# Zeros written from 96 partitions, best logits found while normalising, whole turns rounded by ScalarE, the first expert's matrices loaded side by side

### What does this kernel compute?

```python
# attention of layer 0, per token and channel
key_phase = tanh(key @ Wkp.T + bkp) * phase_scale
bound = value * cos(key_phase), value * sin(key_phase)
retrieved = cumsum_in_chunks_of_64(bound) . (cos(query_phase), sin(query_phase))
out = x + layernorm(retrieved / sqrt(dim)) @ Wo.T + bo
# experts of layer 0
top_k_logits, expert_indices = top_k(logits, 2)
buf = zeros((E, expert_capacity, C)); expert_inputs = buf.at[expert, pos].add(x)
o = silu((x @ w_c_fc) * (x @ w_gate)) @ w_c_proj
```

### What does the change do?

The zeros are written by 41 transfers of 96 partitions, not by 32 of 123; each partition still gives five rows, 5120 bytes. The two searches for the best logits move from the routing into the normalising, four tiles at a time. In the attention, the number of whole turns was found and subtracted by two instructions of VectorE; now ScalarE adds the rounding constant, and one instruction of VectorE takes it off again and subtracts, which gives the negative of the angle, so the sine's scale changes its sign. The first expert's three matrices are loaded into places of their own, not one after another into one place; ScalarE takes their high parts, VectorE the low ones. The second layer's routing keeps its own searches.

```diff
-                share = rows0 // 32
-                part = share // ZERO_ROWS
-                for n in range(32):
+                part = 96
+                share = part * ZERO_ROWS
+                for n in range(rows0 // share):
...
+                def find_best(it):
+                    dve.wait_ge(logit.sem, logit.at(it.g))
+                    for t in tiles(it):
+                        i = v.max(best[:, t, :], logits[:, t, :])
+                    i.then_inc(bests.sem, 1)
+
+                def find_which(it):
+                    dve.wait_ge(bests.sem, bests.at(it.g))
+                    for t in tiles(it):
+                        v.max_index(which[:, t, :], best[:, t, :], logits[:, t, :])
+
+                for stage in (norm, centred, logit, bests):
                     stage.open(dve)
                 dve.wait_ge(consts, 32)
-                unrolled(4, ITEMS, (0, measure), (1, centre), (3, keep))
+                unrolled(6, ITEMS, (0, measure), (1, centre), (3, keep), (4, find_best), (5, find_which))
...
-                    dve.wait_ge(scaled.sem, scaled.at(it.g))
-                    dve.wait_ge(angles.sem, angles.at(it.g - 1))
+
+                    dve.wait_ge(rounded.sem, rounded.at(it.g))
                     lane = ph[it.g % PH]
-                    v.tensor_scalar(turns[:], lane[:], ROUND, ROUND, ALU.add, ALU.subtract).then_inc(angles.sem, 1)
-                    dve.wait_ge(angles.sem, angles.at(it.g, 1))
-                    v.tensor_tensor(lane[:], lane[:], turns[:], ALU.subtract).then_inc(angles.sem, 1)
+                    v.scalar_tensor_tensor(out=lane[:], in0=turns[:], scalar=ROUND, in1=lane[:], op0=ALU.subtract, op1=ALU.subtract).then_inc(angles.sem, 1)
...
+                def whole_turns(it):
+                    act.wait_ge(scaled.sem, scaled.at(it.g))
+                    act.wait_ge(angles.sem, angles.at(it.g - 1))
+                    a.activation(turns[:], ph[it.g % PH][:], ACT.Identity, bias=rounder[:, 0:1], scale=1.0).then_inc(rounded.sem, 1)
...
-                    a.activation(to[:, :, 1, :], lane[:], ACT.Sin, scale=FULL_TURN).then_inc(sines.sem, 1)
+                    a.activation(to[:, :, 1, :], lane[:], ACT.Sin, scale=-FULL_TURN).then_inc(sines.sem, 1)
...
-                unrolled(DEPTH, ITEMS, (1, x_high), (2, tanh), (8, z_first), (8, residual), (4, two_sines))
+                act.wait_ge(made, 5)
+                unrolled(DEPTH, ITEMS, (1, x_high), (2, tanh), (3, whole_turns), (8, z_first), (8, residual), (4, two_sines))
...
-                for t in range(NT):
-                    done(v.max(best[:, t, :], logits[:, t, :]))
-                settle()
-                for t in range(NT):
-                    done(v.max_index(which[:, t, :], best[:, t, :], logits[:, t, :]))
-                settle()
+                if not found:
+                    for t in range(NT):
+                        done(v.max(best[:, t, :], logits[:, t, :]))
+                    settle()
...
+        def staged(n):
+
+            if n == 2:
+                half = KD * H0 // 2
+                return [(slice(i * half, (i + 1) * half), out[i][:].rearrange("p t d -> p (t d)")) for i in range(2)]
+            return [(slice(0, KD * H0), (raw, raw_gate)[n][:])]
...
+                for n in range(3):
+                    dve.wait_ge(first_high, n + 1)
+                    for c, place in staged(n):
+                        i = v.tensor_tensor(wt[1][0][:, n, c], place, wt[0][0][:, n, c].bitcast(F32), ALU.subtract)
+                    i.then_inc(first_split, 1)
+                dve.wait_ge(first_split, 3)
+                dve.sem_inc(w_high, 3)
                 dve.wait_ge(consts, 32)
-                for n in range(3):
-                    dve.wait_ge(first_loaded, 16 * n + 16)
-                    v.tensor_copy(wt[0][0][:, n, :], raw[:]).then_inc(w_high, 1)
-                    dve.wait_ge(w_high, n + 1)
-                    v.tensor_tensor(wt[1][0][:, n, :], raw[:], wt[0][0][:, n, :].bitcast(F32), ALU.subtract).then_inc(first_split, 1)
...
-                for n in range(3):
-                    if n:
-                        act.wait_ge(first_split, n)
-                    act.dma_start(raw_as(n), weight(0, n)).then_inc(first_loaded, 16)
+                act.dma_start(raw_as(0), weight(0, 0)).then_inc(first_loaded[0], 16)
+                act.dma_start(raw_gate[:].rearrange("p (k h) -> p k h", h=H0), weight(0, 1)).then_inc(first_loaded[1], 16)
+                for n in range(2):
+                    act.dma_start(out[n][:], weight(0, 2)[:, n * SUB:(n + 1) * SUB, :]).then_inc(first_loaded[2], 16)
                 for stage in (x_high, gated, silu):
                     stage.open(act)
+                for n in range(3):
+                    act.wait_ge(first_loaded[n], 16 if n < 2 else 32)
+                    for c, place in staged(n):
+                        i = a.activation(wt[0][0][:, n, c], place, ACT.Copy)
+                    i.then_inc(first_high, 1)
+                act.wait_ge(consts, 32)
```

More of the change, by code:

```diff
@@ L250, in on_tensor, with normalise_l0 @@
         i.then_inc(self.product, 1)
-def normalise_l0(nc, env, x, xn, mv, std1, logits, buf0, rows0, zeros, zeroed, router_w, rb_rows, first, attn_w, cols0, bo_rows):
+def normalise_l0(nc, env, x, xn, mv, std1, logits, best, which, buf0, rows0, zeros, zeroed, router_w, rb_rows, first, attn_w, cols0, bo_rows):
     TILES = 4
@@ L277, in normalise_l0 @@
         turned, kept = Steps(sem("turned"), 1), Steps(sem("kept"), 1)
-        routed, logit = Steps(sem("routed"), 1), Steps(sem("logit"), 1)
+        routed, logit, bests = Steps(sem("routed"), 1), Steps(sem("logit"), 1), Steps(sem("bests"), 1)
         tail = sem("tail")
@@ L344, in keep @@
                                     rb[:].unsqueeze(1).to_broadcast([P, TILES, 8]), ALU.add).then_inc(logit.sem, 1)
-                for stage in (norm, centred, logit):
+                def find_best(it):
[8 more added lines that the diff above has]
+                for stage in (norm, centred, logit, bests):
                     stage.open(dve)
                 dve.wait_ge(consts, 32)
-                unrolled(4, ITEMS, (0, measure), (1, centre), (3, keep))
+                unrolled(6, ITEMS, (0, measure), (1, centre), (3, keep), (4, find_best), (5, find_which))
                 dve.wait_ge(root.sem, root.at(ITEMS - 1))
@@ L405, in attend_l0 @@
         many = lambda n, c, s, d=F32: [sb(f"{n}{i}", s, d) for i in range(c)]
-        half_pi, tri = sb("half_pi", [P, 1]), sb("tri", [P, P])
+        half_pi, rounder, tri = sb("half_pi", [P, 1]), sb("rounder", [P, 1]), sb("tri", [P, P])
         xt = [many("xt_hi", XT, [P, KD, R], F32R), many("xt_lo", XT, [P, KD, R], F32R)]
@@ L424, in attend_l0 @@
         phased, tanhs, scaled = Steps(sem("phased"), 1), Steps(sem("tanhs"), 1), Steps(sem("scaled"), 1)
-        angles, sines = Steps(sem("angles"), 2), Steps(sem("sines"), 3)
+        rounded, angles, sines = Steps(sem("rounded"), 1), Steps(sem("angles"), 1), Steps(sem("sines"), 3)
         valued, bounds, summed = Steps(sem("valued"), 1), Steps(sem("bounds"), 1), Steps(sem("summed"), 1)
@@ L458, in _ @@
                 p.memset(half_pi[:], HALF_PI).then_inc(made, 1)
+                p.memset(rounder[:], ROUND).then_inc(made, 1)
                 p.memset(tri[:], 1.0).then_inc(made, 1)
-                pool.wait_ge(made, 2)
+                pool.wait_ge(made, 3)
                 p.affine_select(out=tri[:], in_=tri[:], compare_op=ALU.is_ge, fill=0.0, base=0,
                                 pattern=[[1, P]], channel_multiplier=-1).then_inc(made, 1)
-                pool.wait_ge(made, 3)
+                pool.wait_ge(made, 4)
                 p.memset(tri[0:CHUNK, CHUNK:P], 0.0).then_inc(made, 1)
@@ L482, in send @@
                     if it.g == 0:
-                        pool.wait_ge(zeroed, 16 * 32)
+                        pool.wait_ge(zeroed, 16 * (E0 * ROWS0 // (96 * ZERO_ROWS)))
                         Carrier.carry(pool)
@@ L600, in two_sines @@
                         sine(it.g)
-                for stage in (high, tanhs, z_high, base, sines):
+                for stage in (high, tanhs, rounded, z_high, base, sines):
                     stage.open(act)
-                act.wait_ge(made, 4)
-                unrolled(DEPTH, ITEMS, (1, x_high), (2, tanh), (8, z_first), (8, residual), (4, two_sines))
+                act.wait_ge(made, 5)
+                unrolled(DEPTH, ITEMS, (1, x_high), (2, tanh), (3, whole_turns), (8, z_first), (8, residual), (4, two_sines))
             @block.tensor
@@ L609, in _ @@
                 t_ = nc.tensor
-                pe.wait_ge(made, 4)
+                pe.wait_ge(made, 5)
                 def turn_x(it):
@@ L675, with route @@
 BF16 = mybir.dt.bfloat16
-def route(nc, env, name, logits, experts, choices, segments, cap, expert_rows, trash, picks, beside=None):
+def route(nc, env, name, logits, experts, choices, segments, cap, expert_rows, trash, picks, beside=None, found=None):
```

(25 more changed lines are left out.)

### What does the profiler show before the change?

The page is one execution under the profiler, slowest core; times in us unless marked ns, Lnnn a source line. Parts: engine busy times, 40 slices in busy tenths (PEclk is TensorE's granted clock), DMA queues, the critical chain, the costliest instruction groups (busy, mean ns, idle before and its releaser), DMA issues. The chain is left out here.

```text
span 4475.2 us, 69573 instructions
## 1 busy us (share of the span) xinstructions
PE 3674.4 (82%) x20878; PEld 3011.3 (67%) x20880; DVE 2477.6 (55%) x4973; ACT 1678.5 (38%) x2977; POOL 1983.0 (44%) x1754
## 2 busy tenths in 40 slices
PE   7038895999999999999654399999978859999998
PEld 7025664888888888888543277777767746777776
DVE  4037994333333333333377577777753347777776
ACT  1016662322233322233110355555533335555553
POOL 1028882333334333332486154444536634445444
PEclk9989997999999999999755699999989979999999
DMA  4122332111111111110286122222125521111111
GB/s 148 80 68 79 94 97 79 56 37 47 57 42 50 47 38 56 45 44 27 81 252 202 50 64 66 66 66 66 57 73 158 168 92 49 55 54 53 56 51 34
DMA packets 220449, 336.06 MB, mean 75 GB/s; under 512 B 24816, under 2 KB 162800, under 8 KB 220096
## 3 DMA queue, kind: packets, MB, share of 16 engines
q1 hardware_dynamic: 200208, 279.74, 19.5%
q0 software_dynamic: 18432, 50.36, 3.7%
q10 hardware_dynamic: 1584, 3.15, 0.2%
HBM read 187.98 MB, written 145.16 MB: 74 GB/s over the span
## 5 line engine op out<-in xcount | busy, mean ns | idle before, releaser
L1081 POOL TENSOR_TENSOR m_ht_lo<-m_act,m_ht_hi 128x492 fp32r<-128x492 f32 x320 | 399.0, 1247 | 938.7 <-DVE m_ht_hi L1033 938.7
L1117 ACT ACTIVATE m_gate<-m_pG,m_gate_bias 128x492 f32<-128x492 f32 x320 | 215.3, 673 | 985.6 <-PE m_pG L1160 955.4
L1039 DVE SCALAR_TENSOR_TENSOR m_prod<-m_pH,m_cols,m_gate 128x492 f32<-128x492 f32 x320 | 233.6, 730 | 581.9 <-ACT m_gate L1117 455.5
L1175 PE MATMUL m_pO<-m_w_hi,m_ht_hi 128*123 128x256 f32 x1280 | 370.6, 290 | 48.7 <-POOL m_ht_lo L1081 47.3
L1175 PE MATMUL m_pO<-m_w_hi,m_ht_lo 128*123 128x256 f32 x1280 | 359.7, 281 | 0.0
L1175 PE MATMUL m_pO<-m_w_lo,m_ht_hi 128*123 128x256 f32 x1280 | 359.4, 281 | 0.0
L1858 POOL TENSOR_TENSOR mb_seg_hi<-mb_da_hi,mb_upto 128x1024 fp32r<-128x1024 f32 x64 | 120.8, 1888 | 410.7 <-DVE mb_yz L1964 367.0
L1858 POOL TENSOR_TENSOR mf_seg_hi<-mf_da_hi,mf_upto 128x1024 fp32r<-128x1024 f32 x64 | 120.8, 1888 | 400.3 <-DVE mf_yz L1964 358.7
L1175 PEld LDWEIGHTS m_pO<-m_w_hi,m_ht_hi 128*123 128x123 f32 x1280 | 235.8, 184 | 65.6 <-POOL m_ht_lo L1081 63.7
L1160 PE MATMUL m_pH<-m_xt_hi,m_w_hi 128*128 128x492 f32 x640 | 246.9, 386 | 23.2 <-issue 23.2
L1160 PE MATMUL m_pG<-m_xt_lo,m_w_hi 128*128 128x492 f32 x640 | 251.6, 393 | 0.0
(11 more groups left out here) (447 smaller groups left out, 10876.3 us busy)
## 6 DMA issues: line engine op xcount, KB each, us to landing
m_raw<-in_w_experts SPq DMA_DIRECT2D x32, 768.0 KB, 4.8
dram_buf<-zeros SPq DMA_DIRECT2D x32, 615.0 KB
m_x_in<-dram_buf SPq DMA_DIRECT2D x40, 492.0 KB
dram_out<-m_out SPq DMA_DIRECT2D x40, 492.0 KB
dram_xt<-c_xt SPq DMA_DIRECT2D x64, 256.0 KB, 3.0
mf_xt<-dram_xt SPq DMA_DIRECT2D x64, 256.0 KB
mb_xt<-dram_xt SPq DMA_DIRECT2D x64, 256.0 KB
dram_buf<-zeros SPq DMA_DIRECT2D x32, 320.0 KB
```

Source lines behind the costliest of these rows:

```text
L1039: v.scalar_tensor_tensor(out=prod[hc % 2][:], in0=pH[hc % 2][:], scalar=cols[:, 0, bass.ds(e, 1), hc:hc + 1].rearrange("p o c -> p (o c)") ...
L1081: p.tensor_tensor(ht[1][:, hc, :], act_f[hc % 2][:], ht[0][:, hc, :].bitcast(F32), ALU.subtract).then_inc(h_low.sem, 1)
L1117: a.activation(gate[hc % 2][:], pG[hc % 2][:], ACT.Identity, bias=gate_bias[u][:, hc:hc + 1]).then_inc(gated.sem, 1)
L1175: last = t_.matmul(pO[half][0:GP, t, :], ht[a][:, hc, sub * GP:(sub + 1) * GP], pj(b, u, hc), start=(n == 0), stop=(n == 3 * HC - 1))
```

### What were the times without the change?

| | us |
|---|---|
| median of 3 runs (lowest to highest) | 4478.58 (4475.17 to 4482.28) |
| the profiled execution | 4476.98 |
| its span in the trace | 4475.2 |
| TensorE busy in the span | 3674.4 |
| VectorE busy | 2477.6 |
| ScalarE busy | 1678.5 |
| GpSimd busy | 1983.0 |

### What happened to the run time?

The edit saved 4.4% of the run time.

The kernel after takes 4279.08 us (median of 4 runs, 4276.03 to 4284.23) against 4477.06 us of the kernel before beside it (4475.17 to 4482.28). The ratio is 0.9557, with a 95% interval of 0.9541 to 0.9574, so 198 us are gone. The profiled execution took 4276.03 us, with a span of 4274.3 us.

The account below looks back on a forecast made before the run. The front was taken as bound by no engine's work, its zero fill on 3 of 16 DMA engines; in the attention, TensorE idled for the bound product. Sum: 4478.6 - 165 - 1 - 15 - 6 = 4292 us, range 4268 to 4314 us.

Parts of the forecast that it names:

- The attention's term: Attention: one combined instruction replaces VectorE's rounding and subtraction; at most 1 us an item over 32 items, half taken, 15 us.
- The fill: Front of the kernel: 96 partitions let all 16 DMA engines share the zero fill; 165 us off VectorE's pause before the routing.
- The new rate: Zero fill on 16 engines: its 20.15 MB take 50 to 68 us in place of about 250 us, ending under the normalising.
- The searches: Routing: leaving out 13 us of VectorE's searches gives about 1 us, as the scan waits 4.43 us for TensorE.
- some 1.5 us: Before the routing: what is left of VectorE's 168.1 us idle for the last searches and the block's end.
- The bound: Attention: TensorE at 90% busy leaves at most 1 us an item to gain.
- The first expert: First expert: loads side by side overlap but share three DMA engines with the token loads of 123 partitions; 6 us gained.

### Why was the prediction right?

The forecast of 4292 us lies 13 us over the measured 4279.1 us, and its range of 4268 to 4314 us holds it. The attention's term was less than half of what was measured, 18 us short; the other terms lie within 1.2 us of the traces. That the total is only 13 us off is in part luck: the rest of the kernel, put at no change, took 4.8 us longer in the trace.

**The fill, 165 us forecast for the start of the routing: 165.0 us in the traces, and this is the main cause of the measured outcome.** With nothing changed but the zeros' transfers, from 123 to 96 partitions, the kernel before went from 4480.2 to 4311.1 us, and the routing started 167.1 us earlier; the searches that moved in front of it take 2.1 us of that back. 123 partitions of 5120 bytes went to 3 of 16 DMA engines (a share of 0.19 at 80 GB/s), 82 partitions to 2 (0.13 at 53 GB/s, and 4572.8 us for the kernel), 96 partitions to 16 (0.94 to 1.00). The Trainium skill states the rule behind it: in "DMA: Bandwidth & Descriptors", under "Why a DMA increments its semaphore by 16 and not by 1", a transfer uses the largest number of engines up to 16 that divides its outermost size on both sides. The traces agree at all three sizes. Nobody needed the zeros yet. What the phase's end waited for in the kernel before was the hand-out of the last transfer:

```profile
254.55 7.49 SPq L297 DMA_DIRECT2D dram_buf<-zeros  x1
```

It ended at 262.0 us, the routing started at 263.3 us, and the last bytes moved until about 285 us. The hand-outs took 7.5 us each in the median, about the 7.9 us that 615 KB need at 80 GB/s, so the queue went at the pace of the three engines. The new rate was over-rated, though not so that it counted: I took 50 to 68 us for the fill and an end under the normalising. It took 69 us and ended 2.4 us behind the last logits, but its hand-out took 65.4 us of the 67 us that there were, and the hand-out is what the phase waits for.

**The searches, 1 us gained by leaving them out of the routing, forecast: 0.8 us in the traces, and a loss of 1.3 us with what they cost in front of it.** That their 13 us would turn into waiting was right, as the scan waits for TensorE, which prepares the attention's weights first: the wait grew from 4.43 to 16.86 us. With the searches put back into the routing that stretch took 43.6 us in place of 42.8 us, so 0.8 us was saved there. But the searches for the last tiles now stand between the last logits and the phase's end: the routing starts at 98.3 us with them and at 96.2 us without. For these and for the block's end the forecast named some 1.5 us, though taking 165 us off a pause of 168.1 us leaves 3.1 us; 3.1 us is also what was measured, 2.1 us of searches and 1.07 us of pause. The totals do not show the part: with the searches back the kernel took 4274.7 us, 4273.3 to 4284.1.

**The attention, 15 us forecast: 33.0 us measured.** This is the step that was mis-sized: "TensorE at 90% busy leaves at most 1 us an item; over 32 items I take half". The bound was nearly right, taking half of it was not. From one bound product to the next it was (703.6 - 350.3) / 31 = 11.40 us before and (505.6 - 187.0) / 31 = 10.28 us after, so 1.12 us an item against the bound's 1, and TensorE went from 90% busy (500 to 600 us) to 100% (300 to 400 us). VectorE's rounding and subtraction took 2.64 + 2.15 = 4.79 us an item, and the one instruction that replaced them takes 2.53 us. So 2.3 us came free on the engine that TensorE waited for, twice as much as TensorE's idle time of 1.1 us, and most of that went: over the attention TensorE waited 33.8 us for the bound product before and 6.6 us after. The estimate of 1.3 to 2.2 us for the new instruction was too low as well, and did no harm, as what came free was still more than the idle time. With the two instructions put back the kernel took 4311.0 us; with ScalarE still rounding but two instructions on VectorE it took 4309.5 us. ScalarE's added 1.14 us an item cost nothing from item to item that these runs show, but the pipeline starts later: from the first transpose to the first bound product it is 45.9 to 48.7 us in the five kernels where ScalarE rounds and 39.4 to 43.6 us in the three where it does not. The granted clock of these stretches differs too, 0.78 to 0.83 against 0.81 to 0.88, and no run separates the two. Between the kernels before and after, at 0.81 and 0.80, it is 2.3 us, which is why 35.3 us behind the first bound product make 33.0 us in all.

**The first expert, 6 us forecast: 7.1 us in the traces**, and 7.7 us between the trace with the loads put back one after another, and the splits with them, and that of the kernel after; the medians of these two kernels, 4283.8 and 4279.1 us, differ by 4.7 us, within their intervals. The third matrix was there 9.2 us sooner after the loads' start, and about 2 us of that were lost behind it, where its high part takes ScalarE 2.00 us and took VectorE 1.23 us. The reason given, that loads side by side share three engines with the token loads of 123 partitions, agrees with the trace: after 535 us the share is 0.19 at 74 GB/s, and the third matrix is not complete before 547.0 us. These are the windows of the kernel after:

```profile
525.00:530.00 5.00, 0.00 (x0) 0.00 (x0) 2.29 (x1) 1.91 (x1) 0.00 (x0) 0.50 1.02 421
530.00:535.00 5.00, 0.00 (x0) 0.00 (x0) 0.00 (x0) 1.47 (x1) 0.00 (x0) 0.50 0.92 235
535.00:540.00 5.00, 0.00 (x0) 0.00 (x0) 2.29 (x1) 0.44 (x1) 0.00 (x0) 0.50 0.19 74
540.00:547.00 7.00, 1.90 (x8) 1.52 (x8) 0.00 (x0) 0.00 (x0) 0.00 (x0) 0.50 0.19 75
```

A share of 0.19 is 3 of 16 engines: by it, thirteen are done by 535 us, and the matrix's last parts come over the three that also carry tokens. No run here loaded the tokens in another way, so how much that would give stays open.

**The rest, unchanged by forecast: +4.8 us in the two traces.** The same stretch, with the same code, lies between 3713.7 and 3722.1 us in the six other traces, so it varies by more than this. All six lie above the 3710.4 us of the one trace of before, though; no part of the change is shown to cause that, and the cause stays open.

### What carries over to other kernels?

Before anything else, look at the DMA share: a flat 0.19 is 3 of 16 engines. Here 123 and 82 partitions, whose divisors are poor, left 13 and 14 engines idle, and 96 used them all. A queue that nobody waits for can still hold a phase's end, if it must hand out everything first. When an engine's freed time is larger than the idle time of the one that waits for it, as 2.3 us were against 1.1 us here, count the whole idle time as gain and not half of it. And work that only fills a wait is better left there than moved in front of a barrier: the searches filled 13 us of waiting, and moving them cost 1.3 us by the traces.

### What did the runs show of the hardware?

Sixteen engines did not write at 16 / 3 of the rate of three. One engine moved 26.7 GB/s where three worked and 26.5 where two did, but with 16 at a share of 0.94 to 1.00 the fill ran at 292 to 329 GB/s, 18 to 21 GB/s for each. At 16 x 26.6 = 426 GB/s the 20.15 MB would have taken 47 us; their hand-out took 65 us, and the last of them moved 69 us after the first was handed out.

By their lengths, VectorE's instruction of two operands from SBUF and GpSimd's multiplication ran one after the other and not side by side. The timelines of both in the kernel after:

```profile
299.54 3.70 DVE L522 SCALAR_TENSOR_TENSOR a_ph<-a_turns,a_ph 128x1024 f32<-128x1024 f32 x1
...
312.52 1.39 DVE L522 SCALAR_TENSOR_TENSOR a_ph<-a_turns,a_ph 128x1024 f32<-128x1024 f32 x1
```
```profile
299.76 2.39 POOL L481 TENSOR_TENSOR a_ph<-a_ph,l_scale 128x1024 f32<-128x1024 f32 x1
...
310.44 2.38 POOL L481 TENSOR_TENSOR a_ph<-a_ph,l_scale 128x1024 f32<-128x1024 f32 x1
```

Beside the 2.39 us of GpSimd the instruction took 3.70 us, close to the sum of these 2.39 us and the 1.21 us of the shortest of its 32 executions. Where a multiplication was already ending (310.44 + 2.38 = 312.82 us) it took 1.39 us. The Trainium skill says in "SBUF — State Buffer", under "SBUF: two separate sides", that such instructions of VectorE and those of GpSimd which read SBUF share a pair of ports, which one of them holds for the length of its instruction. The lengths agree. The Trainium skill also says there that the one which starts first gets the pair; here VectorE shows a start 0.22 us ahead and still ended 1.1 us behind GpSimd, but GpSimd's times in a profile are rough, so this pair alone does not settle it. GpSimd's small reciprocal root rose as well, from 1185 ns with the rounding back on VectorE to 1718 ns; that it now waits behind the longer instruction is a guess.
